# Sort of the edge keys in two parts, row statistics in its hand-overs, and the gate column scaled on ScalarE

**Profiler page.** One profiled execution on the slowest core, in us unless ns is written; L12 is line 12 of the kernel. 1 busy time (PEld: TensorE's weight loads), 2 busy tenths in 40 slices (PEclk: granted clock), 3 DMA queues, 4 the chain that ended last, 5 costly groups with the idle time before them and its releaser, 6 DMA issues. The chain is left out here.

```text
span 2274.1 us, 39221 instructions
## 1 busy us (share of the span) xinstructions
PE 1916.9 (84%) x11060; PEld 1683.7 (74%) x11060; DVE 1809.6 (80%) x5049; ACT 772.0 (34%) x1591; POOL 1249.5 (55%) x1134
## 2 busy tenths in 40 slices
PE   3665378877677899999999999945999999999997
PEld 2554255555466788888888887945999999999997
DVE  9777678888878677777777776477899999999995
ACT  1443111111110111111111111241666676666764
POOL 0000167777777677777777776001555655565553
PEclk9678689999888999999999999568999999999998
DMA  6233246666666444444444443351788888888883
GB/s 201 86 105 113 63 141 190 181 190 182 206 222 194 120 133 133 132 133 134 141 137 134 132 135 93 114 168 57 218 234 239 224 226 234 238 226 228 231 239 72
DMA packets 247628, 374.14 MB, mean 165 GB/s; under 512 B 36968, under 2 KB 188141, under 8 KB 247502
## 3 DMA queue, kind: packets, MB, share of 16 engines
q1 hardware_dynamic: 178644, 222.95, 30.6%
q0 software_dynamic: 64096, 145.69, 24.5%
q10 hardware_dynamic: 4762, 4.06, 0.6%
HBM read 305.54 MB, written 67.05 MB: 164 GB/s over the span
## 5 line engine op out<-in xcount | busy, mean ns | idle before, releaser
L488 POOL DMA_INDIRECT b_arena<-gt_d,b_idx x880 | 841.9, 957 | 289.0 <-issue 256.9
L1168 PE MATMUL b_bank<-b_arena,b_hot 128*128 128x256 f32 x1760 | 466.9, 396 | 98.0 <-DVE b_hot L703 49.0
L717 DVE TENSOR_TENSOR g_acc<-g_acc,b_bank 128x256 f32 x880 | 368.5, 419 | 182.9 <-PE b_bank L1168 179.9
L1168 PEld LDWEIGHTS b_bank<-b_arena,b_hot 128*128 128x128 f32 x1760 | 336.4, 198 | 191.7 <-DVE b_hot L703 106.8
L1675 POOL DMA_INDIRECT out<-b_yw,r_slot_row x112 | 205.7, 1837 | 249.2 <-DVE b_yw L1801 232.2
L1709 PE MATMUL b_bank<-b_part 128*128 128x256 f32 x2688 | 334.3, 284 | 3.7 <-DVE b_part L1805 3.7
L1709 PEld LDWEIGHTS b_bank<-b_part 128*128 128x128 f32 x2688 | 329.0, 193 | 4.0 <-issue 4.0
L703 DVE TENSOR_SCALAR_CACHE_REDUCE b_hot<-g_iota_b,b_low 128x128 f32<-128x128 f32 x880 | 297.4, 339 | 20.2 <-issue 14.0
L1762 ACT ACTIVATE b_hT<-b_bank,w_vec 128x256 f32<-128x256 f32 x448 | 225.2, 503 | 205.4 <-PE b_bank L1709 203.9
L1723 PE MATMUL b_bank<-b_w_hi,b_part 128*128 128x256 f32 x896 | 257.9, 288 | 0.0
L1723 PE MATMUL b_bank<-b_w_lo,b_part 128*128 128x256 f32 x896 | 253.3, 283 | 0.0
(11 more groups left out here) (294 smaller groups left out, 2769.1 us busy)
## 6 DMA issues: line engine op xcount, KB each, us to landing
w_E<-in_ffn_W SPq DMA_DIRECT2D x112, 1024.0 KB, 6.9
b_arena<-gt_d,b_idx POOLq DMA_INDIRECT x880
kx_d<-b_groups SPq DMA_DIRECT2D x49, 256.0 KB, 3.5
b_groups<-kx_d SPq DMA_DIRECT2D x7, 1792.0 KB, 10.1
w_b2e<-in_ffn_b SPq DMA_DIRECT2D x56, 128.0 KB, 3.4
g_acc<-in_x SPq DMA_DIRECT2D x7, 896.0 KB, 16.2
xn_d<-b_groups SPq DMA_DIRECT2D x49, 128.0 KB, 1.8
xT_d<-b_groups SPq DMA_DIRECT2D x49, 128.0 KB, 1.8
```

The source lines that it names most:

```text
L488: pool.indirect_dma_start(out=rows[:, i % RING], out_offset=None, in_=gt_d, in_offset=bass.IndirectOffsetOnAxis(ap=idx_s[:, i:i + 1], axis ...
L717: v.tensor_tensor(tile, tile, item_bank(i), ALU.add).then_inc(added, 1)
L1168: pe.matmul(item_bank(i), hot[:, i % (2 * UNIT)], rows[:, i % RING], start=True, stop=True).then_inc(summed, 1)
```

**Old kernel.**

| | us |
|---|---|
| median of 3 runs | 2276.45 (2272.34 to 2279.12) |
| the profiled execution, its own time | 2275.94 |
| its span | 2274.1 |
| TensorE matmul, weight load busy | 1916.9, 1683.7 |
| VectorE, ScalarE, GpSimd busy | 1809.6, 772.0, 1249.5 |

**Computes.**

```python
xn = _layernorm(x, axis=-1)                    # row statistics of x
x = x + gnn(xn, src, dst) + mix(xn)            # gnn: segment_sum(xn[edge_col], edge_row) + xn, then W1, W2
# experts: two of eight for each token
top_p, top_idx = jax.lax.top_k(probs, 2)
weights = top_p / top_p.sum(axis=-1, keepdims=True)
out = (weights[:, :, None] * sel).sum(axis=1)
```

**Patch.** The key columns from phase 11 on are worked in two parts, 0 to 512 and 512 to 896, with part 1 three steps behind part 0, and each part has its own hand-over. The bn_stats run in seven groups, one in each of the first seven hand-overs; the chain that makes rstd from them runs in the eighth. The table tiles now start in phase 11, one of them between the landings of the two parts. Nine of the eleven weight folds move from before the sort into the phases 8 to 10. In the later block ScalarE makes the gate column of the one-hots, one column of items at a time, from a tile `place` that VectorE writes.

```diff
+            TABLES_FROM = 11
+            after_cols = {12: 3, 13: 4, 14: 4, 15: 4, 16: 5, 17: 5}
+            after_rows = {k: 4 for k in range(TABLES_FROM, 17)}
+            APART, LAG = 11, 3
+            def folds_in(k):
+                return range(2 + 3 * (k - 8), 5 + 3 * (k - 8)) if k <= 10 else ()
...
+                def apart(step, n, landed, seen, done):
+                    ends = [ch.k, ch.k]
+                    for i in range(n + LAG):
+                        for half, j in ((0, i), (1, i - LAG)):
+                            if 0 <= j < n:
+                                if j == 0:
+                                    v.wait_ge(landed, seen + half + 1)
+                                ch.settle(running=ch.k - ends[half])
+                                step(j, *HALF_BANKS[half])
+                                ends[half] = ch.k
+                                if j == n - 1:
+                                    ch.settle()
+                                    v.sem_inc(done, 1)
+                def row_stats(g):
+                    v.wait_ge(x_in, 16 * NG)
+                    for t in range(7):
+                        ch.tick(v.bn_stats(stats[:, 7 * g + t, :], acc[:, 7 * g + t, :]))
+                def between(n):
+                    if n < NG:
+                        row_stats(n)
+                    elif n == NG:
+                        row_norms()
...
-                v.sem_inc(rows_done, 1)
-
-                v.wait_ge(x_in, 16 * NG)
-                for g in range(NG):
-                    for t in range(7):
-                        ch.tick(v.bn_stats(stats[:, 7 * g + t, :], acc[:, 7 * g + t, :]))
...
+                v.sem_inc(rows_done, 2)
+                between(0)
                 for k in range(ROW_PHASES + 1, PHASES + 1):
+                    if k <= APART:
+                        v.wait_ge(cols_in, 2 * m)
+                        for j in range(m):
+                            by_col(j, 0, WIDTH)
+                            ch.settle()
+                        v.sem_inc(cols_done, 2)
+                        between(2 * m - 1)
+                    elif k < PHASES:
+                        apart(by_col, m, cols_in, 2 * (m - 1), cols_done)
+                    else:
+                        v.wait_ge(cols_in, 2 * m)
+                        by_col(0, 0, WIDTH)
+                        apart(lambda j, lo, hi: by_col(j + 1, lo, hi), m - 1, cols_in, 2 * (m - 1), cols_done)
+                    if k < APART:
+                        v.wait_ge(rows_in, 2 * m)
+                        for j in range(ROW_PHASES):
+                            by_row(j, 0, WIDTH)
+                            ch.settle()
+                        v.sem_inc(rows_done, 2)
+                        between(2 * m)
+                    else:
+                        apart(by_row, ROW_PHASES, rows_in, 2 * (m - 1), rows_done if k < PHASES else sorted_)
...
                 step = 0
                 for k in range(ROW_PHASES + 1, PHASES + 1):
+                    here = after_cols.get(k, 0)
+                    to_cols(k, 0)
+                    for _ in range(here // 3):
+                        table(step)
+                        step += 1
+                    to_cols(k, 1)
+                    for _ in range(here - here // 3):
+                        table(step)
+                        step += 1
...
@@ the later block: ScalarE
+                a.wait_ge(gates_ready, 1)
+                gates = wgt[:].rearrange("p a n -> p (a n)")
+                for g in range(ACOLS // COLS):
+                    a.wait_ge(place_ready, g + 1)
+                    at_least(a, slot_mm, g - 1)
+                    for c in range(COLS):
+                        n = g * COLS + c
+                        a.activation(hot_high[:, g % 2, c, 1, :], place[:, g % 2, c, :], ACT.Identity,
+                                     scale=gates[:, n:n + 1]).then_inc(gates_hot, 1)
@@ the later block: VectorE
                 def expand(g):
+                    at_least(v, gates_hot, COLS * (g - 1))
+                    ch.tick(v.tensor_tensor(place[:, s], over(slot_high, HALVES),
+                                            node_ids[:, 0:HALVES].unsqueeze(1).broadcast_to([P, COLS, HALVES]), ALU.is_equal))
+                    ch.settle()
+                    v.sem_inc(place_ready, 1)
                     at_least(v, slot_mm, g - 1)
-                    ch.tick(v.tensor_tensor(hot_high[:, s, :, 1, :], over(slot_high, HALVES), ...
-                    link(v.tensor_tensor(hot_low[:, s], ...), running=1)
-                    link(v.tensor_tensor(hot_high[:, s, :, 0, :], hot_high[:, s, :, 1, :], over(entry, HALVES), ALU.mult))
-                    link(v.tensor_tensor(hot_high[:, s, :, 1, :], hot_high[:, s, :, 1, :], over(gates, HALVES), ALU.mult))
+                    ch.tick(v.tensor_tensor(hot_low[:, s], over(slot_low, P), ...
+                    link(v.tensor_tensor(hot_high[:, s, :, 0, :], place[:, s], over(entry, HALVES), ALU.mult))
                     v.sem_inc(hot_ready, 1)
```

More of the change, by code:

```diff
@@ L469, in _ @@
                     pool.wait_ge(hm, g + 2)
-                pool.wait_ge(sorted_, 1)
+                pool.wait_ge(sorted_, 2)
                 pool.dma_start(chunk_d.rearrange("(b p) c -> p b c", p=P), by_block(key[sorted_at].bitcast(I32))).then_inc(chunks_out, 16)
@@ L596, in exchange, with in_rows @@
                     ch.tick(v.tensor_tensor(hi_out, lo, hi, ALU.max))
-                def in_rows(a, s, flip=False):
-                    halves = lambda buf: buf.rearrange("p (m t s) -> p m t s", t=2, s=s)
+                def in_rows(a, s, flip=False, lo=0, hi=WIDTH):
+                    halves = lambda buf: buf[:, lo:hi].rearrange("p (m t s) -> p m t s", t=2, s=s)
                     x, y = halves(key[a]), halves(key[1 - a])
@@ L602, in in_rows, with in_cols @@
                     exchange(x[:, :, 0, :], upper(x), y[:, :, 0, :], upper(y))
-                    ch.settle()
-                def in_cols(a, s):
+                def in_cols(a, s, lo=0, hi=WIDTH):
                     x, y = key[a], key[1 - a]
-                    whole = WIDTH // (2 * s) * (2 * s)
-                    if whole:
-                        halves = lambda buf: buf[:, 0:whole].rearrange("p (m t s) -> p m t s", t=2, s=s)
+                    whole = lo + (hi - lo) // (2 * s) * (2 * s)
+                    if whole > lo:
+                        halves = lambda buf: buf[:, lo:whole].rearrange("p (m t s) -> p m t s", t=2, s=s)
                         exchange(halves(x)[:, :, 0, :], halves(x)[:, :, 1, :], halves(y)[:, :, 0, :], halves(y)[:, :, 1, :])
-                    met = max(WIDTH - whole - s, 0)
+                    met = max(hi - whole - s, 0)
                     if met:
@@ L614, in in_cols, with row_norms @@
                         exchange(x[:, lower], x[:, upper], y[:, lower], y[:, upper])
-                    alone = slice(whole + met, min(whole + s, WIDTH))
+                    alone = slice(whole + met, min(whole + s, hi))
                     if alone.start < alone.stop:
                         ch.tick(v.tensor_copy(y[:, alone], x[:, alone]))
-                    ch.settle()
+                def apart(step, n, landed, seen, done):
[15 more added lines that the diff above has]
+                        ch.tick(v.bn_stats(stats[:, 7 * g + t, :], acc[:, 7 * g + t, :]))
+                def row_norms():
+                    ch.settle()
+                    mean_var(v, link, stats, stat_mean[:], var[:], stat_a[:])
+                    link(v.tensor_scalar(stat_a[:], var[:], LN_EPS, None, ALU.add))
+                    rsqrt(v, link, rstd[:], stat_a[:], stat_b[:])
+                    link(v.tensor_tensor(stat_a[:], rstd[:], rstd[:], ALU.mult))
+                    link(v.tensor_tensor(stat_a[:], stat_a[:], var[:], ALU.mult))
+                    link(v.tensor_scalar(stat_a[:], stat_a[:], LN_EPS, None, ALU.add))
+                    rsqrt(v, link, rz[:], stat_a[:], stat_b[:])
+                    link(v.scalar_tensor_tensor(stat_a[:], stat_mean[:], -1.0, rstd[:], ALU.mult, ALU.mult))
+                    v.sem_inc(stats_ready, 1)
+                def between(n):
[3 more added lines that the diff above has]
+                        row_norms()
                 a = 0
@@ L633, in _ @@
[L633 to L639, removed]
@@ L640, in _ @@
-                v.sem_inc(stats_ready, 1)
+                v.sem_inc(rows_done, 2)
+                between(0)
                 for k in range(ROW_PHASES + 1, PHASES + 1):
                     _, a, _, b = homes[k]
[L644 to L653, removed]
+                    m = k - ROW_PHASES
+                    by_col = lambda j, lo, hi: in_cols((a + j) % 2, 1 << (m - 1 - j), lo, hi)
+                    by_row = lambda j, lo, hi: in_rows((b + j) % 2, 1 << (ROW_PHASES - 1 - j), False, lo, hi)
+                    if k <= APART:
[20 more added lines that the diff above has]
```

(191 more changed lines are left out.)

10 lines of the change are left out of this document (removed).

**Outcome.** Faster: a run takes 1.7% less time than it did.

| | before | after |
|---|---|---|
| median of the executions, us | 2274.39 (4 runs, 2271.81 to 2279.12) | 2235.16 (4 runs, 2234.90 to 2236.05) |
| ratio after / before | | 0.9825, 95% interval 0.9811 to 0.9838 |
| the profiled execution, its span, us | 2275.94, 2274.1 | 2234.90, 2233.2 |

What follows compares the result with a forecast made beforehand. VectorE was taken to bound the sort and the placing of the items, one after the other; 2276 - 14.5 - 8 - 12 = 2242 us, predicted as 2243 us, range 2230 to 2260.

Steps and rivals of the forecast that it cites:

- Row statistics into the hand-overs: In the sort: 16.1 us of bn_stats and 2.4 us of links hidden, first hand-over now paid (about 4 us); net -14.5 us.
- Key columns in two parts: In the sort: two parts with a lag of three steps overlap most of twelve later hand-overs; 35 - 12 - 15, net -8 us.
- 15 us for the split operations: In the sort's split phases: four shorter instructions a step (1.26 against 1.19 us) and unpaired steps cost roughly 1.2 us a phase.
- the 1 us that I left in every hand-over: In the twelve later hand-overs of the sort: about 1 us each stays, since ScalarE and TensorE tables stand between the landings.
- The way to slower that the forecast named: In 93 split steps: fixed cost of some 0.15 us paid twice more each, +29 us; with other gains failing, 2291 us.
- Gate column on ScalarE: In placing the items: one VectorE operation (0.974 us) goes in each of 14 groups, new wait takes 0.1 us back; -12 us.
- the limit of 4.1 us a group that the forecast named for ScalarE: In placing the items, slower case: seven scalings take 0.586 us each, 4.1 us a group, so nothing is won there.

**Why the prediction was right, and which sizes were off.**

The forecast was 2243 us with a range of 2230 to 2260, made of three gains; the kernel takes 2235.16 us. The main cause of the gain is that VectorE, which bounds the sort and the placing of the items, stands idle less in the sort and leaves one operation of the placing to ScalarE: 26.1 us come from the sort and 10.9 us from the placing, of 40.9 us between the two spans. A hand-over below is the time from VectorE's last step on one layout of the keys to its first on the next, in which TensorE turns the keys and ScalarE copies them back.

**Row statistics into the hand-overs: forecast -14.5 us, measured -14.0 us** (80.25 to 66.29 us from the end of phase 7 to the row part of phase 11). With the statistics put back in one piece the kernel took 2251.38 us, 16.2 us more, and this stretch 83.13 us. The reasoning held: a group of seven bn_stats takes 2.39 us and fits into a hand-over, and the first hand-over, hidden behind the statistics before, is paid now. It takes 3.0 us (42.84 to 45.87) where the forecast had about 4. What the forecast left out is that moving the tables and the weight folds changes the hand-overs themselves. The turning ahead of phase 11's column part (seven blocks, 14 records) took 1.83 us before, with table work ahead of it, and takes 3.36 us after, behind 4.87 us in which TensorE stood idle:

```profile
113.36 1.83 PE L1084 MATMUL b_bank<-b_arena 128*128 128x128 f32 x14 [2.37 <-DVEq L653]
```

```profile
91.84 3.36 PE L1150 MATMUL b_bank<-b_arena 128*128 128x128 f32 x14 [4.87 <-DVEq L694]
```

The one ahead of phase 10 went from 1.83 to 3.36 us too, and both show as waits of 1.50 us that the statistics don't cover, 3.0 us that the forecast had at nothing. The one ahead of phase 9 went the other way, from 3.36 to 1.83 us, and its hand-over from 4.03 to 2.50 us. So it is partly luck that the total came within 0.5 us of the forecast: what it left out cancels for the most part.

**Key columns in two parts: forecast -8 us, measured -12.1 us** (145.35 to 133.23 us). This is the term that was mis-sized. The forecast set 35 us of hand-overs, 12 us left after the change, and 15 us for the split operations. Measured are 33.0 us of waits before, 5.4 us after, and 15.5 us more of everything else (145.35 - 33.0 = 112.3 us became 133.23 - 5.4 = 127.8 us). So the cost of the parts was right (1.2 us for each of thirteen row and column parts, which the forecast called phases), and the step that failed is the 1 us that I left in every hand-over because table tiles stand between the landings. They do stand there, but they hardly hold VectorE up: its three steps of lag last 2.0 us for one part and 2.4 us for the other, longer than the turning and the copy of a part (1.8 us in the hand-over to phase 14's column part, from 151.87 to 153.67 us), and TensorE was done with the tile there 0.52 us before the second part was ready. Most hand-overs show 0.22 us; only the one to phase 17, whose first step joins both parts, still costs 2.5 us. And not all 12.1 us belong to the two parts: with one part, and the tables spread over the phases as in the change, the stretch took 142.94 us, so 2.4 us came with the moved tables, which the forecast did not have, and 9.7 us with the parts.

The cost is read from the timeline of the kernel after, in the paired stretch and in the unpaired one:

```profile
158.34 0.42 DVE L600 TENSOR_TENSOR b_arena<-b_arena 128x256 f32<-128x256 f32 x1
158.67 0.42 DVE L601 TENSOR_TENSOR b_arena<-b_arena 128x256 f32<-128x256 f32 x1
159.01 0.35 DVE L600 TENSOR_TENSOR b_arena<-b_arena 128x192 f32<-128x192 f32 x1
...
159.55 0.42 DVE L600 TENSOR_TENSOR b_arena<-b_arena 128x256 f32<-128x256 f32 x1
```

```profile
155.53 0.43 DVE L600 TENSOR_TENSOR b_arena<-b_arena 128x256 f32<-128x256 f32 x1
155.88 0.42 DVE L601 TENSOR_TENSOR b_arena<-b_arena 128x256 f32<-128x256 f32 x1
156.33 0.43 DVE L600 TENSOR_TENSOR b_arena<-b_arena 128x256 f32<-128x256 f32 x1
```

A paired step takes 159.55 - 158.34 = 1.21 us, against 1.19 us for the whole step before: the two parts' operations don't wait for each other, and they start before the one ahead has ended (0.33 us apart at 0.42 us each), which pays for their number. A step of one part alone takes 156.33 - 155.53 = 0.80 us for part 0, since it waits for itself. The way to slower that the forecast named, a fixed 0.15 us paid twice more in each of 93 steps, 29 us, added durations, where the time from one start to the next counts.

Two controls carry this. With all columns in one part, twelve waits of 30.5 us in all came back, and the stretch took 142.94 us. With two parts but no lag between them, the same instructions took 159.83 us and the kernel 2265.04 us: more waits (40.8 us) than in one part. It is the overlap of one part's hand-over with the other part's steps that gives the time, and not the shorter operations.

The Trainium skill, page "Perfetto Trace Analysis", section "Optimizing Scalar/DVE Operations", says that where VectorE isn't saturated but causes bubbles on other engines, breaking its instructions up may let work complete sooner. The trace agrees for two parts with the lag: VectorE was busy 109.44 of 145.35 us, and 13.6 us more busy time (109.44 to 123.07) bought 25.7 us less idle time (35.9 to 10.2). Without the lag the same breaking up made the stretch 14.5 us longer than before.

**Gate column on ScalarE: forecast -12 us, measured -10.9 us** (61.50 to 50.56 us). Putting it back alone cost 10.6 us of the kernel's time. A group went from 4.02 to 3.25 us, 0.77 us where 0.87 was forecast: the removed operation was worth 1.00 us by its pitch, and the new wait costs 0.23 us (the first two operations start 1.13 us apart, 0.90 us before), where the forecast had 0.97 and 0.1. The scalings take 2.06 us a group, as estimated (2.1 us), below VectorE's 3.25 us, so the limit of 4.1 us a group that the forecast named for ScalarE did not show.

**Not forecast:** 4.2 us in the gathers between 268 and 1511 us (1243.11 to 1238.94). The change doesn't touch them. In four variants of the changed kernel that stretch took 1238.6, 1239.2, 1240.9 and 1242.9 us without a pattern in what they changed, and the kernel before alone spread over 14.8 us in ten executions (2269.11 to 2283.90). I take it as spread of single executions; what causes it is open. It matters for the sum: the spans differ by 40.9 us where the three terms add up to 34.5, and of the 6.4 us more, 4.1 are the key columns' and 4.2 are these, with 1.9 us lost elsewhere.

**What to carry to other kernels.**

Where one engine works through dependent steps and hands the data to others between them, split the data and let one part run behind the other by as many steps as a hand-over is long; then check with no lag, because the split itself costs and only the lag pays (here lags of three steps and of none were tried, no other). Cost a split by the time from the start of one independent operation to the start of the next, and not by their durations. Independent work of the waiting engine fits into the hand-overs that remain, but what is moved away from or to the engines that do the hand-over can slow it.

**What the runs showed of the hardware.**

- The same turning of seven 128 x 128 float32 blocks took 1.83 us at a granted clock of 1.00 and 3.36 us near 0.50. It took 3.36 us after 4.87 us in which TensorE stood idle; it also did right behind 32 short matmuls of a weight fold, 4.6 us in all, with no idle time between (the turning ahead of phase 10 after the change). It took 1.83 us after 2.37 us of idle time with table work before it. So moving work on TensorE lengthened two of VectorE's hand-overs by 1.5 us each and shortened one by as much. The windows around the turnings, the kernel before first, then the two of the kernel after (granted clock third from the end):

```profile
112.00:115.70 3.70, 2.34 (x19) 2.29 (x20) 1.22 (x3) 1.07 (x3) 0.00 (x0) 1.00 0.49 167
```

```profile
73.50:77.00 3.50, 3.37 (x15) 3.06 (x14) 2.39 (x7) 2.83 (x5) 0.00 (x0) 0.50 0.00 0
...
91.50:95.50 4.00, 3.36 (x14) 3.06 (x14) 2.62 (x8) 0.86 (x2) 0.00 (x0) 0.51 0.00 2
```

- A wait of VectorE for its own last operation costs 0.11 us: independent operations of 448 columns start 0.54 us apart, dependent ones 0.65 us; for 256 columns it is 0.34 and 0.45 us. The Trainium skill, page "VectorE: DVE Perf Modes", section "The DRAIN you can't avoid", reports that for eight copies a semaphore after each cost nothing extra. In this kernel's steps it does cost, and the measurement decides: a paired step of the two parts takes 1.21 us for four operations and doesn't pay it, a step of one part alone does, 0.80 us for two operations of 256 columns.
